# A top-k search moved from scores to their exponentials, with a one-operand compare on VectorE

## The edit

The exponentials of a step are now made ahead of its search, in two buffers used in turn, and ScalarE makes them before its first count of signs instead of after it. VectorE's compare is a `tensor_scalar` that writes 1 where a score is under the threshold and counts those; it had been a `scalar_tensor_tensor` with a broadcast column as second tensor. GpSimd multiplies this by the exponentials where it had added the scores, and the search and the final keep both read exponentials only. The score buffer is given back after the second compare and not after the keep. VectorE's own semaphore becomes two, used by even and odd steps, and the one of the step before is cleared in the middle of a step instead of at its end. The flag of a missed rank is read ahead of the choice of tiles, and its bank is given back after the first maximum of the second round. The two tiles are chosen in one chain of operations instead of two chains. The indirect stores of GpSimd stand at the end of steps 3 and 5 (before: 4 and 6), and the second half of the spread keys is made in step 2 (before: step 0). The buffers, the routing table and the views of it (`done`, `starts` and others) grow to match; that part of the diff is left out.

```diff
@@ -463,7 +465,8 @@
         def _(pool):
             seq = Count()
             for dst, value in ((ones[:, :], 1.0), (ident[:, :], 0.0), (minus_half[:, :], -0.5),
-                               (x1T[:, 0:1], 0.0), (vals1[:, :, :, 0:D1 + 1], 1.0), (vals1[:, :, :, D1 + 1:QUAD], 0.0), (taken[:, :], TAKEN)):
+                               (x1T[:, 0:1], 0.0), (vals1[:, :, :, 0:D1 + 1], 1.0), (vals1[:, :, :, D1 + 1:QUAD], 0.0),
+                               (seen_less[:, :, 0], TOPK - 1.0 - W0), (seen_less[:, :, 1], TOPK - 1.0 - W1)):
                 pool.memset(dst, value).then_inc(pool_did, seq.up())
             pool.memset(tri[:, :], 1.0).then_inc(pool_did, seq.up())
...
 
             def below(n, h):
 
-                pool.wait_ge(above_ready, 1)
-                pool.sem_inc(above_ready, -1)
-                pool.tensor_tensor(work[:, h, :], work[:, h, :], S[n % AHEAD][:, h, :], ALU.add).then_inc(below_ready, 1)
+                pool.wait_ge(E_ready, 1)
+                pool.sem_inc(E_ready, -1)
+                pool.wait_ge(under_ready, 1)
+                pool.sem_inc(under_ready, -1)
+                if h == 1:
+                    pool.sem_inc(S_free, 1)
+                pool.tensor_tensor(work[:, h, :], work[:, h, :], E[n % 2][:, h, :], ALU.mult).then_inc(below_ready, 1)
 
             def rank_rows():
 
...
@@ -546,7 +553,6 @@
 
                 pool.wait_ge(kept_ready, 1)
                 pool.sem_inc(kept_ready, -1)
-                pool.sem_inc(S_free, 1)
                 pool.sem_inc(E_free, 1)
 
             def normalise(m):
@@ -642,7 +648,7 @@
                     probs_kept()
                 if n == STEPS - 1 and "F" in on:
                     spread_keys(0)
-                if n == 0 and "B" in on:
+                if n == 2 and "B" in on:
                     spread_keys(P // 2)
                 if "A" in on:
                     below(n, 0)
@@ -681,9 +687,9 @@
                     pool.sem_inc(x2res_ready, 1)
                 if n == 4 and "F" in on:
                     normalised(x2, x2pre, 3, x2_ready)
-                if n == 4 and "D" in on:
+                if n == 3 and "D" in on:
                     write_rows()
-                if n == 6 and "C" in on:
+                if n == 5 and "C" in on:
                     scatter_rows()
                 if n == STEPS - 1 and "C" in on:
                     rows_scattered()
@@ -751,7 +757,7 @@
             act.wait_ge(w_small, 11 * 16)
             act.sem_inc(setup_done, 1)
             act.sem_inc(S_free, AHEAD)
-            act.sem_inc(E_free, 1)
+            act.sem_inc(E_free, 2)
 
             def exp1():
 
@@ -822,8 +828,8 @@
                 act.sem_inc(E_free, -1)
                 for h in range(2):
                     for t, (c0, c1) in enumerate(COLS):
-                        last = act.activation(E[:, h, c0:c1], S[n % AHEAD][:, h, c0:c1], ACT.Exp, bias=negmax[n % AHEAD][:, h, t:t + 1])
-                last.then_inc(E_ready, 1)
+                        last = act.activation(E[n % 2][:, h, c0:c1], S[n % AHEAD][:, h, c0:c1], ACT.Exp, bias=negmax[n % AHEAD][:, h, t:t + 1])
+                    last.then_inc(E_ready, 1)
 
             def count(m, ready, neg_t, out):
 
@@ -855,10 +861,10 @@
                     scores_out(n + 2)
                 if live(it, n, -2):
                     probs_out()
+                if "A" in on:
+                    exp_scores(n)
                 if live(it, n, 1):
                     count(n + 1, guessed, fit[(n + 1) % 2][:, 0, :], signsum[0])
-                if "A" in on:
-                    exp_scores(n)
                 if n == 0 and "C" in on:
                     values1_out(1)
@@ -930,7 +936,8 @@
 
         @block.vector
         def _(dve):
-            seq = Count()
+            seqs = [Count(), Count()]
+            seq, dve_did = seqs[0], dve_dids[0]
@@ -975,16 +982,15 @@
 
             units = [(2 * h + t, h, c0, c1) for h in range(2) for t, (c0, c1) in enumerate(COLS)]
 
-            def count_above(n, h):
+            def count_under(n, h):
 
                 if h == 0:
                     dve.wait_ge(threshold_ready, 1)
                     dve.sem_inc(threshold_ready, -1)
                 for u, _, c0, c1 in units[2 * h:2 * h + 2]:
-                    last = dve.scalar_tensor_tensor(out=work[:, h, c0:c1], in0=S[n % AHEAD][:, h, c0:c1], scalar=threshold[:, u:u + 1],
-                                                    in1=taken[:, 0:1].broadcast_to([P, c1 - c0]), op0=ALU.is_ge, op1=ALU.mult,
-                                                    accum_out=above[:, u:u + 1])
-                last.then_inc(above_ready, 1)
+                    last = dve.tensor_scalar(work[:, h, c0:c1], S[n % AHEAD][:, h, c0:c1], threshold[:, u:u + 1], 0.0,
+                                             ALU.is_lt, ALU.add, accum_out=under[:, u:u + 1])
+                last.then_inc(under_ready, 1)
 
             def upper_eight(h, got):
 
@@ -998,11 +1004,14 @@
                     dve.match_replace(work[:, h, c0:c1], window[:, u, 0:8], work[:, h, c0:c1], -BIG).then_inc(dve_did, seq.up())
                     got[u] = seq.n
 
-            def lower_eight(got):
+            def lower_eight(got, counted):
 
                 for u, h, c0, c1 in units:
                     dve.wait_ge(dve_did, got[u])
                     dve.max(window[:, u, 8:WINDOW], work[:, h, c0:c1]).then_inc(dve_did, seq.up())
+                    if u == 0:
+                        dve.wait_ge(dve_did, counted)
+                        dve.sem_inc(bank_free[BANK["miss"]], 1)
 
             def choose_kth():
 
@@ -1018,7 +1027,7 @@
                 did = Count()
                 dve.wait_ge(dve_did, seq.n)
                 for r in range(TOPK // 8):
-                    src = S[n % AHEAD] if r <= 1 else work
+                    src = E[n % 2] if r <= 1 else work
                     if r > 0:
                         for u, h, c0, c1 in units:
                             dve.match_replace(work[:, h, c0:c1], top[:, u, :], src[:, h, c0:c1], -BIG).then_inc(repair_did, did.up())
@@ -1037,10 +1046,8 @@
                 dve.sem_inc(missed_full, -1)
                 dve.tensor_reduce(missed_n[:, :], psum("miss")[0:1, 0:4], AX.X, ALU.max).then_inc(dve_did, seq.up())
 
-            def repair(n, counted):
-
-                dve.wait_ge(dve_did, counted)
-                dve.sem_inc(bank_free[BANK["miss"]], 1)
+            def repair(n):
+
                 dve.wait_ge(rank_ready, 1)
                 dve.sem_inc(rank_ready, -1)
                 n_missed = dve.value_load(missed_n[0:1, 0:1])
@@ -1066,16 +1073,14 @@
 
             def probs_wanted():
 
-                dve.wait_ge(E_ready, 1)
-                dve.sem_inc(E_ready, -1)
                 dve.wait_ge(P_free, 1)
                 dve.sem_inc(P_free, -1)
 
             def keep(n):
 
                 for u, h, c0, c1 in units:
-                    dve.scalar_tensor_tensor(out=Pr[n % 2][:, PROBS[h][u % T]:PROBS[h][u % T] + c1 - c0], in0=S[n % AHEAD][:, h, c0:c1],
-                                             scalar=kth[:, u:u + 1], in1=E[:, h, c0:c1], op0=ALU.is_ge, op1=ALU.mult,
+                    dve.scalar_tensor_tensor(out=Pr[n % 2][:, PROBS[h][u % T]:PROBS[h][u % T] + c1 - c0], in0=E[n % 2][:, h, c0:c1],
+                                             scalar=kth[:, u:u + 1], in1=E[n % 2][:, h, c0:c1], op0=ALU.is_ge, op1=ALU.mult,
                                              accum_out=psumA[:, u:u + 1]).then_inc(dve_did, seq.up())
                 dve.wait_ge(dve_did, seq.n)
                 dve.reciprocal(rsumA[n % 2][:, :], psumA[:, :]).then_inc(kept_ready, 1)
@@ -1103,9 +1108,16 @@
                 dve.sem_inc(yout_full, 1)
 
             def flush():
-                if seq.n:
-                    dve.wait_ge(dve_did, seq.n)
-                    dve.sem_inc(dve_did, -seq.reset())
+                for i in range(2):
+                    if seqs[i].n:
+                        dve.wait_ge(dve_dids[i], seqs[i].n)
+                        dve.sem_inc(dve_dids[i], -seqs[i].reset())
+
+            def settle(i):
+
+                if seqs[i].n:
+                    dve.wait_ge(dve_dids[i], seqs[i].n)
+                    dve.sem_inc(dve_dids[i], -seqs[i].reset())
 
             def statistics(src, i):
                 for t in range(T):
@@ -1161,22 +1173,25 @@
 
             def choose_tiles(i):
 
+                both = backlog[:, :, :].rearrange("p i e -> p (i e)")
+                dve.tensor_tensor(backlog[:, :, :], arrived.unsqueeze(1).broadcast_to([P, 2, EXP + 1]), done, ALU.subtract).then_inc(dve_did, seq.up())
+                dve.wait_ge(dve_did, seq.n)
+                dve.max(longest[:, :], both).then_inc(dve_did, seq.up())
+                dve.wait_ge(dve_did, seq.n)
+                dve.tensor_tensor(taken_up[:, :, :], both.unsqueeze(1).broadcast_to([P, T, 2 * (EXP + 1)]),
```

(92 more changed lines are left out.)

1 line of the change is left out of this document (removed).

## What the kernel has to compute

```python
def _L0_attn_ref(x, Wq, Wk, Wv, pre_proj, post_proj, mem_k, mem_v, Wout, bout):
    # H = 16 heads of DH = 64, NUM_MEM = 64, TOPK = 64
    ...
    k = jnp.concatenate([mk, k], axis=2)
    v = jnp.concatenate([mv, v], axis=2)
    dots = jnp.einsum('bhid,bhjd->bhij', q, k) * SCALE
    dots = jnp.einsum('bhij,hk->bkij', dots, pre_proj)
    ...
    dots = jnp.where(causal[None, None], mask_value, dots)
    kth = jax.lax.top_k(dots, TOPK)[0][..., -1:]
    dots = jnp.where(dots < kth, mask_value, dots)
    attn = jax.nn.softmax(dots, axis=-1)
    attn = jnp.einsum('bhij,hk->bkij', attn, post_proj)
    out = jnp.einsum('bhij,bhjd->bhid', attn, v)
    ...

x = _layernorm(x + _L0_attn_ref(...), axis=-1)
x = _layernorm(x + _L0_ffn_ref(...), axis=-1)
x = _layernorm(x + _L1_attn_ref(...), axis=-1)
x = _layernorm(x + _L1_ffn_ref(...), axis=-1)    # top-1 of 8 experts
```

## The kernel as it stood

| | |
|---|---|
| median of 3 runs | 4328.11 us (4327.43 to 4334.99) |
| the profiled execution: its own time, and its span | 4330.88 us, 4329.2 us |
| TensorE busy | 3794.3 us (88%) |
| TensorE weight loads busy | 3125.4 us (72%) |
| VectorE busy | 3687.9 us (85%) |
| ScalarE busy | 3140.1 us (73%) |
| GpSimd busy | 2459.3 us (57%) |
| mean granted clock of TensorE | 0.945 |

### Its profile

How to read it: one execution, slowest core, us unless ns; L and a number is a source line. 1 busy time by engine, 2 the same in 40 slices (tenths; PEclk the granted TensorE clock), 3 DMA queues, 4 the chain that set the end, 5 groups by cost and what they waited for, 6 DMA issues and landing times. The chain is left out here.

```text
span 4329.2 us, 104248 instructions
## 1 busy us (share of the span) xinstructions
PE 3794.3 (88%) x25678; PEld 3125.4 (72%) x25678; DVE 3687.9 (85%) x13316; ACT 3140.1 (73%) x9004; POOL 2459.3 (57%) x5855
## 2 busy tenths in 40 slices
PE   7878889999999999989979999999999999988756
PEld 5466777777777777777767777777777777776645
DVE  2499999999999999999999999999999999898323
ACT  0467888888887788888768778888878888776321
POOL 0266666666666666666656666666666666566222
PEclk9899999999999999999989999999999999998865
DMA  1000000000000000000000000000000000000013
GB/s 37 4 4 4 4 6 17 17 19 19 18 19 18 19 10 16 18 19 18 19 16 19 15 11 18 18 18 19 18 19 18 19 15 10 17 18 17 28 48 90
DMA packets 53772, 82.04 MB, mean 19 GB/s; under 512 B 9308, under 2 KB 40418, under 8 KB 52996
## 3 DMA queue, kind: packets, MB, share of 16 engines
q1 hardware_dynamic: 48132, 64.79, 5.1%
q0 software_dynamic: 4864, 9.00, 0.7%
HBM read 64.78 MB, written 10.10 MB: 17 GB/s over the span
## 5 line engine op out<-in xcount | busy, mean ns | idle before, releaser
L488 POOL TENSOR_TENSOR work<-work,S 128x512 f32<-128x512 f32 x512 | 652.0, 1274 | 752.1 <-POOLq L527 405.5
L1462 PE MATMUL bank<-ident,E 128*128 128x128 f32 x4096 | 582.3, 302 | 225.2 <-PEq L1374 225.2
L1462 PEld LDWEIGHTS bank<-ident,E 128*128 128x128 f32 x4096 | 540.6, 213 | 258.0 <-issue 257.2
L984 DVE SCALAR_TENSOR_TENSOR work<-S,threshold,taken 128x192 f32<-128x192 f32 (+1 forms) x1024 | 579.5, 603 | 79.7 <-DVEq L982 79.6
L1427 PE MATMUL bank<-ident,Pr 128*128 128x128 f32 x4096 | 557.5, 289 | 61.5 <-PEq L1374 61.2
L1427 PEld LDWEIGHTS bank<-ident,Pr 128*128 128x128 f32 x4096 | 499.2, 197 | 154.4 <-issue 154.4
L716 ACT ACTIVATE PT<-bank 128x512 f32<-128x512 f32 x512 | 305.7, 597 | 381.5 <-ACTq L790 381.1
L558 POOL TENSOR_SCALAR Pr<-Pr,rsumA 128x192 f32<-128x192 f32 (+1 forms) x1024 | 497.1, 501 | 79.0 <-POOLq L501 77.1
L1401 PE MATMUL bank<-keys,xT 128*128 128x192 f32 (+1 forms) x2048 | 503.0, 390 | 17.2 <-PEq L1374 17.0
L835 ACT ACTIVATE signs<-S,neg_t 128x192 f32<-128x192 f32 (+1 forms) x1024 | 507.9, 508 | 4.8 <-ACTq L831 4.5
L835 ACT ACTIVATE signs<-S,fit 128x192 f32<-128x192 f32 (+1 forms) x1024 | 504.5, 496 | 3.3 <-ACTq L831 3.2
(11 more groups left out here) (226 smaller groups left out, 7997.5 us busy)
## 6 DMA issues: line engine op xcount, KB each, us to landing
wst<-experts_dram SPq DMA_DIRECT2D x70, 578.0 KB, 4.0
vals<-experts_dram SPq DMA_DIRECT2D x10, 578.0 KB, 4.4
xs<-sorted_dram SPq DMA_DIRECT2D x70, 65.0 KB, 2.4
xload<-L_attn_x_dram SPq DMA_DIRECT2D x32, 128.0 KB, 2.1
xres<-L_attn_x_dram SPq DMA_DIRECT2D x32, 128.0 KB, 2.1
out_dram<-yout,ids_i POOLq DMA_INDIRECT x80, 2.4
sorted_dram<-xrow,slot_i POOLq DMA_INDIRECT x64, 2.4
keys<-sorted_dram SPq DMA_DIRECT2D x10, 65.0 KB, 2.5
```

Source lines behind the costliest of these rows:

```text
L488: pool.tensor_tensor(work[:, h, :], work[:, h, :], S[n % AHEAD][:, h, :], ALU.add).then_inc(below_ready, 1)
L984: last = dve.scalar_tensor_tensor(out=work[:, h, c0:c1], in0=S[n % AHEAD][:, h, c0:c1], scalar=threshold[:, u:u + 1], in1=taken[:, 0:1].br ...
L1462: last = pe.matmul(b[:, (2 * jt + t) * P:(2 * jt + t + 1) * P], E1[:, t, h, jt * P:(jt + 1) * P], ident[:, :], start=True, stop=True)
```

## On the chip

Faster: a run takes 2.5% less time than it did.

| | before | after |
|---|---|---|
| median of the runs | 4331.55 us (4327.43 to 4337.02, 4 runs) | 4226.59 us (4217.01 to 4229.15, 4 runs) |
| profiled execution, span | 4329.2 us | 4215.0 us |
| VectorE busy | 3687.9 us | 3535.5 us |
| TensorE busy | 3794.3 us | 3757.5 us |
| mean granted clock | 0.945 | 0.950 |

The ratio is 0.9753, with a 95% interval of 0.9732 to 0.9773: 105 us less. The lines are the page's groups of the kernel after. The first and the last, the compare and the match-replace, answer to the earlier trace rows; the two between are the final keep and the upper maxima (the first round of the eight-maximum instruction).

What follows compares the result with a forecast made beforehand. VectorE's program order was taken to pace a step, TensorE close behind. Compare 199 us, choice 35 and waits 15 made 250 us of VectorE time; 75 to 80% let through, about 193 us, gave 4135 us, range 4065 to 4225.

Steps and rivals of the forecast that it cites:

- the main term: VectorE's 1024 compares: one operand was to cut each from 603 to the match-replace's 409 ns, about 199 us of VectorE time.
- the clash: Part of the compare's 199 us: a 320-column compare took 2.23 us beside GpSimd's spread of keys; this collision was to go.
- The share that reaches the end: 75 to 80% of VectorE's 250 us, about 193 us, with TensorE's 895 us of work per 1000 limiting the rest.
- The choice of tiles: On VectorE, one chain was to take about 1.8 us instead of 3.0, giving 35 us over some 30 iterations.
- The price feared for the exponentials: ScalarE's exponentials still arrive last, pushing product, maxima and keep back by 0.3 us in each of 256 steps.
- The strongest way to a slower end: Late exponentials delay 256 steps and TensorE's waits eat the compare's gain: 4405 us; any slower result had chance 0.04.
- The two semaphores in turn and the flag read ahead of the choice: On VectorE, not waiting at each step's end and reading the flag earlier: perhaps 15 us more.

## Afterwards

### Why the prediction was right in direction and too large

The forecast was 4135 us, 193 us less than before, between 4065 and 4225 us: 250 us saved on VectorE, of which three quarters or a little more reach the end. The change took 4226.6 us, 105 us less than the kernel before beside it. That is the slow edge of the range, and both factors were off.

**What set the outcome: VectorE's compare no longer waits for GpSimd.** With the compare alone changed to one operand in the kernel before, with GpSimd multiplying by the scores where it had added them (a kernel that leaves out the right choice in rows with a negative 64th score), the time was 4209.7 us against 4330.0, a ratio of 0.9715 (0.9695 to 0.9735); the whole change took 4226.6. With the whole change made but the two-operand compare put back it took 4297.3. Before, 102 of the 1024 compares were over 700 ns long, and their time above the median of their size, which is 419 ns for 192 columns and 548 ns for 320, came to 125 us: 49 us in step 0 and 50 us in step 7, where GpSimd spreads keys for 1.89 us, 18 us in step 5, and the rest in single ones. These rows of the kernel before, from its timeline, show the kind of step 5: the first product runs late, behind the issue of an indirect store, and the second compare meets it.

```profile
2012.95 0.98 POOL L605 DMA_INDIRECT out_dram<-yout,ids_i  x1 [0.30 <-POOLq L527]
...
2013.93 1.30 POOL L488 TENSOR_TENSOR work<-work,S 128x512 f32<-128x512 f32 x1
...
2014.39 1.06 DVE L984 SCALAR_TENSOR_TENSOR work<-S,threshold,taken 128x192 f32<-128x192 f32 x1
```

After, not one compare was over 0.57 us, under the same spreads of keys. With the compare's form untouched and one of the two spreads moved away from it, its mean fell from 603 to 555 ns and the time from 4335.5 to 4312.0 us. The Trainium skill, SBUF — State Buffer, Who interferes with whom, says of this that "A DVE instruction with two SBUF inputs contends with a GpSimd instruction that reads SBUF", and that the order of issue decides which of the two blocks. This case's trace agrees: a two-operand compare begun at 2040.78 us, 0.02 us after GpSimd's spread, took 2.23 us. In the other order it is GpSimd that loses, though less, as the compare is short: a spread that began 0.21 us after such a compare took 2.09 us and not 1.89, and the compare kept its 0.55.

```profile
600.58 0.55 DVE L984 SCALAR_TENSOR_TENSOR work<-S,threshold,taken 128x320 f32<-128x320 f32 x1
...
600.79 2.09 POOL L587 TENSOR_TENSOR keys<-kT,routing 64x1024 f32<-64x1024 f32 x1
```

The same section leaves the form of `tensor_scalar` that also writes its accumulator out of those that can contend. The trace agrees with that as well: none of the 1024 compares of the kernel after was long, and none of its 64 spreads took over 1.89 us.

**The size of the main term was wrong.** The prediction took the one-operand compare to last as long as the match-replace, 409 ns, and so 194 ns times 1024, 199 us. It lasts 475 ns: 408 ns for 192 columns and 542 ns for 320. That is only some 7 ns under the clean two-operand form. So the term is 128 ns times 1024, 131 us, and nearly all of it is the clash. The prediction named the clash as a part of the term; it is the term, and the one-operand form gives little beside it. As an estimate from these numbers, with 131 us for this term its sum would have been some 181 us and the gain some 140 us, still 35 us too much; the rest of the miss is in the share.

**The share that reaches the end was wrong in its reason.** The prediction let three quarters of VectorE's savings through and laid the rest on TensorE, whose work it held fixed. With the compare alone, VectorE was busy 126 us less and the time fell by 120 us: nearly all came through. TensorE's own busy time fell by 45 us with it (3794 to 3749 us), and the mean granted clock of the steady stretch rose from 0.98 to 0.99; how much of the 120 us came by that was not separated. The whole change cut VectorE's busy time by 152 us and the time by only 105 us, and part of the difference is a wait that the new order of ScalarE makes. The 1.70 us of exponentials now stand ahead of ScalarE's count of signs; GpSimd stands in the wait for that count with the second product behind, and VectorE's idle time ahead of its upper maxima went from 22 to 81 us (33 us with the compare alone). While the pipeline fills nothing covers that: the first 16 steps took 218 us, against 197 with the compare alone. With the product put ahead of that wait they took 199 us. In the steady stretch the same reordering gained nothing (3265 against 3266 us for 224 steps), since the wait moved to the flag and to the deviations of step 1. What keeps the rest of the 47 us from the end was not shown.

**The choice of tiles was right.** It was expected to go from 3.0 to about 1.8 us and to save 35 us of VectorE's time. It went from 2.99 to 1.85 us (medians) in the 28 choices of the pipeline, 32 us in all, and from 2.7 to 1.6 us in the 12 of the last stage, and with two chains and the flag behind them the kernel took 26 us more (4252.6). The flag's part of these 26 us was not measured by itself.

**The price feared for the exponentials did not come.** The strongest way to a slower end, 4405 us, was that the exponentials arrive last and hold up GpSimd's product. In the new order of ScalarE they ended 1.5 us ahead of the compare on the mean. With the old order put back they ended 0.5 us behind it, and the kernel took 4253.2 us, 27 us more than the change and far under that 4405 us.

**What the parts sum to.** The rest of the change without the compare's new form gave 33 us (4297.3 against 4330.0), the form alone 120 us, both together 105 us. Part of the overlap is in the traces: with the form put back the long compares lost 107 us to clashes and not 125, since those of step 5 were gone (from 28 to 1). Both parts can claim those 18 us. That the move of the store to step 3 removes them is argued from the rows above; it was not run alone. The two semaphores in turn and the flag read ahead of the choice, together expected to give perhaps 15 us of VectorE's time, were not run alone either.

### What to carry to other kernels

Before changing the form of an instruction for speed, split its mean into clean runs and long ones. Here a mean of 603 ns was 419 or 548 ns, with one in ten waiting up to 1.7 us for the neighbour engine, and the gain was the waits. To cut the second SBUF operand of a VectorE instruction (one that it reads from the on-chip buffer SBUF) was worth as much here as the clashes it had. It is the part to measure by itself first: alone it took 4209.7 us, and with the reordering around it 4226.6. Where a wait stands in an engine's program order, look at which product stands behind it.

### What the runs showed of the hardware that was not expected

- A compare with one SBUF operand and an accumulator output takes 542 ns for 320 columns and 408 ns for 192, the two-operand form without a clash 548 and 419, the match-replace 477 and 343.
- A clash costs nearly all that is left of the other engine's instruction: begun 0.02 to 0.04 us after a spread of 1.89 us, a compare of 192 columns took 2.07 us and one of 320 columns 2.23 us, some 1.65 and 1.68 us over their lengths without a clash, and these spreads did not grow. With the compare first by 0.21 us, the spread took 2.09 us.
